# Graph attention layer on one core: values laid out by head, and the key tiles' shares turned by transposes and added by VectorE

## The chip, the cores and the metric

One core of a Trainium2 chip. The metric is device time in microseconds of one launch. The engines are TensorE (PE, with its weight loads shown apart as PEld), VectorE (DVE), ScalarE (ACT), GpSimd (POOL) and SyncE (SP), which here only issues DMAs. On-chip memory is SBUF, and PSUM holds what TensorE writes.

## The reference, cut to what matters

`x` has 4096 rows of 256, `adj` is 4096 x 4096 integers, there are 8 heads of 32 columns; everything is fp32.

```python
mask = adj.astype(f32) + eye(n)
q = (h @ Wq.T + bq).reshape(n, 8, 32)          # k and v alike
scores = einsum('nhd,mhd->hnm', q, k) / sqrt(32)
scores = where(mask[None] == 0, -1e9, scores)
attn = softmax(scores, axis=-1)
ctx = einsum('hnm,mhd->nhd', attn, v).reshape(n, 256)
h1 = layer_norm(h + ctx @ Wo.T + bo)
h2 = layer_norm(h1 + relu(h1 @ W1.T + b1) @ W2.T + b2)
```

## The kernel before

Three stages follow one another, each a block in which every engine has a list of its own: the projections (L155 to L441), the attention (L444 to L822) and the output projection with the feed-forward part (L825 on).

**Units.** The attention runs over 128 units. A unit is one head and two tiles of 128 queries (s = 0 and 1) against all 4096 keys. Four units, the heads of a group, share one pair of query tiles; 16 pairs are done for heads 0 to 3 (units 0 to 63), then the same 16 pairs again for heads 4 to 7 (units 64 to 127). Pairs are counted through, 0 to 31; pair p has units 4p to 4p + 3.

**What a unit does.** TensorE makes scores in four parts of 1024 keys for each of the two tiles (`score`, L600); VectorE adds the mask to a part, finds its maximum and puts it into SBUF (`mask_scores`, L740); `find_max` (L753) joins the maxima; ScalarE takes the exponential of half a row at a time (`exponent`, L711). TensorE transposes the exponentials, 64 transposes of 128x128 in 16 fills of four (`turn`, L618), and each fill goes to one of three PSUM banks and is copied to SBUF: three of every four by ScalarE (`copy`, L697), the third of every four by VectorE (`copy`, L761). A fill waits for the copy of the fill three before it.

**Weigh and fold.** `weigh` (L640) multiplies the turned exponentials with the values. In a chunk of 512 keys the four key tiles j go to four groups of 32 partitions of `ctx_ps`, so that after eight chunks the 128 partitions hold four shares that have still to be added, as columns for 256 queries. One unit later VectorE copies them to SBUF (`copy_ctx`, L785), and `fold_tiles` (L663) multiplies them by a matrix `fold` of four stacked 32x32 identities, which turns the columns into rows and adds the four shares in one product; the result lies in the second half of the bank `ctx_ps`, 32 columns for each head. `fold` is built at the start from the identity (L736). After the fourth head of a pair `normalize` (L791) multiplies the 256 columns by the inverse row sums into `ctx_rows`, and SyncE stores them (`store_pair`, L544).

**Order.** The orders of all engines are written out by hand, with v counting units: TensorE's at L677 (scores of unit v + 1 between the transposes of unit v, the fold of unit v - 1, then scores of v + 2, then weigh of v), ScalarE's at L723, VectorE's at L805. VectorE's list for one v ends with the copy of the last part, `find_max` of v + 1, `normalize` of v - 1 (every fourth time) and the first masking of v + 2.

**SyncE's queue.** SyncE issues in one order (L553): for every pair two times `load_tile` (L531: queries in four DMAs, then the diagonal piece and eight pieces of adjacency, each when GpSimd has used the piece two before), then `store_pair` of the pair two before. A pair's queries are loaded when the last scores of the pair two before are made (L535). At pair 16 (TURN), where heads 4 to 7 begin, four loads of keys (`load_k`, L516, four DMAs of 512 KB each) and four of values (`load_v`, L524) stand between them; each waits until its buffer was last used. The values of heads 4 to 7 wait in HBM in `v_late`, a row of 128 columns for each key, so that one head's load is made of strips of 32 columns (128 bytes). GpSimd turns adjacency into masks (`convert_tile`, L122).

What orders weigh before the change:

```python
if v > 0:
    pe.wait_ge(ctx_copied, v)
if v > 0 and v % GROUP == 0:
    pe.wait_ge(normed, v // GROUP)
```

## Time and profile before

| | us |
|---|---|
| median of three runs | 2375.76 (2371.97 to 2379.56) |
| the profiled execution | 2372.11 |
| its span, first to last instruction | 2370.4 |
| TensorE matmuls, busy | 2304.9 (97%) |
| ScalarE, busy | 1912.1 (81%) |
| VectorE, busy | 1817.4 (77%) |
| GpSimd, busy | 1075.3 (45%) |
| TensorE on the fold (512 matmuls, two passes a product) | 67.5, and 76.7 of weight loads beside it |
| DMA | 217.21 MB, 34,896 of 177,945 packets under 512 bytes |

Busy shares are means over the span. Matmuls overlap one another, so times from one start to the next say more than the length of one. The profiled execution is one run; the sum of a prediction is made against it and then set beside the median.

### The profile page before, as it was taken

How to read it: one execution, taken by the hardware profiler on the slowest of the kernel's cores; microseconds unless marked ns; L12 is line 12 of the kernel's file. 1: busy time of each engine (PE TensorE's matmuls, PEld its weight loads, DVE VectorE, ACT ScalarE, POOL GpSimd, SP SyncE). 2: the span in 40 equal slices, each digit the busy share in tenths (PEclk: the TensorE clock that was granted, in tenths of full speed). 3: DMA queues.
4: the chain of work that ended last, by engine and by line, in shares of the span. 5: the costliest groups of instructions: out<-in, count | busy, mean ns of one | idle time of the engine just before them, and what ended most of it. 6: DMA issues, size and time to landing. Idle time of an engine off the chain costs nothing. (4 is left out here: it accounts for less than half of the span.)

```text
span 2370.4 us, 51682 instructions
## 1 busy us (share of the span) xinstructions
PE 2304.9 (97%) x20336; PEld 1801.7 (76%) x20336; DVE 1817.4 (77%) x3636; ACT 1912.1 (81%) x2735; POOL 1075.3 (45%) x735
## 2 busy tenths in 40 slices
PE   7889999999999999999799999999999999989997
PEld 4568888888888888888588888888888888766665
DVE  2378888888888888888588888888888888635454
ACT  3269999999999999999699999999999999922221
POOL 5255555555555555542755555555555553000000
PEclk9989999999999999999899999999999999999999
DMA  8932222222333222248433222222322221301110
GB/s 247 309 91 84 84 86 86 85 86 86 86 85 86 86 86 85 86 110 172 118 90 86 81 84 83 86 86 85 86 83 84 81 86 50 92 21 54 54 35 18
DMA packets 177945, 217.21 MB, mean 92 GB/s; under 512 B 34896, under 2 KB 103760, under 8 KB 177200
## 3 DMA queue, kind: packets, MB, share of 16 engines
q1 hardware_dynamic: 175808, 207.82, 30.8%
q0 software_dynamic: 1904, 6.16, 0.9%
q8 instruction: 161, 2.64, 0.5%
q14 instruction: 72, 0.59, 0.1%
HBM read 182.46 MB, written 23.07 MB: 87 GB/s over the span
## 5 line engine op out<-in xcount | busy, mean ns | idle before, releaser
L747 DVE CUSTOM_DVE_ANT_0 exps<-score_ps,mask 128x1024 f32<-128x1024 f32 x1024 | 1227.5, 1218 | 63.6 <-POOLq L148 18.7
L140 POOL TENSOR_SCALAR mask<-adj_part 128x512 bf16<-128x512 int32 x512 | 980.1, 1924 | 278.4 <-DMA adj_part<-in_adj 261.2
L719 ACT ACTIVATE exps<-exps,neg_max 128x2048 f32<-128x2048 f32 x512 | 1021.7, 1999 | 23.6 <-DVE neg_max L758 23.6
L636 PE MATMUL turn_ps<-ident,exps 128*128 128x128 f32 x8192 | 1001.4, 275 | 4.3 <-ACT exps L719 2.5
L636 PEld LDWEIGHTS turn_ps<-ident,exps 128*128 128x128 f32 x8192 | 921.7, 142 | 82.3 <-ACT exps L719 4.1
L706 ACT ACTIVATE turned_sb<-turn_ps 128x512 f32<-128x512 f32 x1536 | 822.1, 598 | 131.2 <-PE turn_ps L636 131.2
L612 PE MATMUL score_ps<-k_stack,q_stack 128*128 128x512 f32 x2048 | 642.2, 425 | 26.4 <-DVE part_max L747 17.1
L656 PE MATMUL ctx_ps<-turned_sb,v_sb 128*32 128x256 f32 x8192 | 468.6, 381 | 0.0
L612 PEld LDWEIGHTS score_ps<-k_stack,q_stack 128*128 128x128 f32 x2048 | 338.9, 191 | 117.8 <-issue 61.1
L656 PEld LDWEIGHTS ctx_ps<-turned_sb,v_sb 128*32 128x32 f32 x8192 | 253.0, 110 | 200.6 <-issue 46.3
L768 DVE COPY turned_sb<-turn_ps 128x512 f32<-128x512 f32 x512 | 353.2, 690 | 39.3 <-PE turn_ps L636 11.2
L129 POOL TENSOR_SCALAR mask_diag<-adj_diag 128x128 bf16<-128x128 int32 x64 | 41.1, 643 | 594.9 <-DMA adj_diag<-in_adj 594.9
L789 DVE COPY ctx_cols<-ctx_ps 128x256 f32<-128x256 f32 x128 | 54.4, 425 | 214.2 <-PE ctx_ps L656 214.2
L969 PE MATMUL down_ps<-w_cols,hidden 128*128 128x256 f32 x512 | 112.0, 379 | 1.6 <-ACT hidden L1056 1.6
L958 PE MATMUL up_ps<-h_t,w_cols 128*128 128x512 f32 x256 | 112.0, 595 | 1.6 <-ACT h_t L1026 1.6
L969 PEld LDWEIGHTS down_ps<-w_cols,hidden 128*128 128x128 f32 x512 | 97.1, 190 | 16.3 <-ACT hidden L1056 3.2
L719 ACT ACTIVATION_READ_ACCUMULATOR exps<-exps,neg_max 128x1 f32 x512 | 99.5, 194 | 0.0
L1056 ACT ACTIVATE hidden<-up_ps,b_cols 128x512 f32<-128x512 f32 x64 | 44.0, 687 | 68.1 <-PE up_ps L958 68.1
L958 PEld LDWEIGHTS up_ps<-h_t,w_cols 128*128 128x128 f32 x256 | 48.0, 190 | 60.3 <-issue 59.2
L672 PEld LDWEIGHTS ctx_ps<-fold,ctx_cols 128*128 128x128 f32 x512 | 76.7, 190 | 11.7 <-DVE ctx_cols L789 1.0
L747 DVE DVE_READ_ACCUMULATOR2_ANT part_max<- 128x1 f32 x1024 | 85.0, 83 | 0.0
L1026 ACT ACTIVATE h_t<-c_turn_ps 128x512 f32<-128x512 f32 x16 | 8.7, 595 | 81.8 <-PE c_turn_ps L948 81.8
(77 smaller groups left out, 695.5 us busy)
## 6 DMA issues: line engine op xcount, KB each, us to landing
adj_part<-in_adj SPq DMA_DIRECT2D x496, 256.0 KB, 2.8
q_stack<-q_halves SPq DMA_DIRECT2D x256, 64.0 KB, 2.4
q_halves<-halves SPq DMA_DIRECT2D x16, 512.0 KB, 6.9
k_stack<-direct SPq DMA_DIRECT2D x64, 128.0 KB, 4.6
k_stack<-k_halves SPq DMA_DIRECT2D x16, 512.0 KB, 9.4
adj_part<-in_adj POOLq DMA_DIRECT2D x16, 256.0 KB, 5.6
x_rows<-in_x SPq DMA_DIRECT2D x8, 512.0 KB, 7.1
k_halves<-halves SPq DMA_DIRECT2D x8, 512.0 KB, 5.8
```

Of the source, the lines that this page charges most:

```text
L140: nc.gpsimd.tensor_scalar(mask[buf][:, c * CONV:(c + 1) * CONV], adj_part[c % 2][:, :], 0.0, MASKED, ALU.is_equal, ALU.mult).then_inc(adj_ ...
L612: last = nc.tensor.matmul(score_ps[s][:, c * BANK:(c + 1) * BANK], q_stack[pair_buf + s][:, h, :], k_stack[h][:, k * WIDE + c * BANK:k * W ...
L636: last = nc.tensor.transpose(turn_ps[n % TURN_BANKS][:, j * P:(j + 1) * P], part[:, kt * P:(kt + 1) * P], ident[:, :])
L656: last = nc.tensor.matmul(ctx_ps[j * DK:(j + 1) * DK, 0:PAIRED * P], v_sb[:, c * SUB + j, head * DK:(head + 1) * DK], turned_sb[c][:, j, : ...
L672: last = nc.tensor.matmul(ctx_ps[:, start:start + DK], ctx_cols[:, s * P:(s + 1) * P], fold[:, :], start=True, stop=True)
L706: nc.scalar.activation(turned_sb[c][:, :, s, :], turn_ps[fill_number(v, k, f) % TURN_BANKS][:, :].rearrange("p (j n) -> p j n", j=SUB), AC ...
L719: nc.scalar.activation(exps[s][:, cols], exps[s][:, cols], ACT.Exp, bias=neg_max[:, b, s:s + 1], scale=1.0, accum_out=half_sums[:, b, half ...
L747: nc.vector.tensor_tensor_reduce(out=exps[s][:, part_of(u, k)], in0=score_ps[s][:, :], in1=mask[u // GROUP % 2 * PAIRED + s][:, k * WIDE:( ...
L768: nc.vector.tensor_copy(turned_sb[c][:, :, s, :], turn_ps[fill_number(v, k, BY_DVE) % TURN_BANKS][:, :].rearrange("p (j n) -> p j n", j=SU ...
L789: nc.vector.tensor_copy(ctx_cols[:, :], ctx_ps[:, 0:PAIRED * P]).then_inc(ctx_copied, 1)
L958: last = nc.tensor.matmul(up_ps[m % 2][:, :], w1_cols[:, c, m * P:(m + 1) * P], h1_t[par][:, c, :], start=(c == 0), stop=(c == KB - 1))
L969: last = nc.tensor.matmul(down_ps[k][:, s * D:(s + 1) * D], hidden[:, m, (2 * k + s) * P:(2 * k + s + 1) * P], w2_cols[:, m, :], start=(m ...
```

## The change

The values get an axis for the head: `v_sb`, `v_staged` and `v_late` are laid out by head, key tile and column, so that one head's values of a partition lie in 4 KB without a break. The product with `fold` is replaced by two transposes for each unit (`turn_ctx`, at the same place in TensorE's order), after which the four shares lie beside each other in the free dimension of the second half of `ctx_ps`; a reduction on VectorE (`add_tiles`) adds them into `ctx_rows`. Weigh now waits for the reduction of the unit before it. The reduction of a pair's first unit waits for the stores of the pair before. The normalization is done in place in SBUF and moves behind the first masking of the unit after next. Two value loads are moved in SyncE's order.

```diff
-    v_late = nc.dram_tensor("v_late", (N, P), fp32, kind="Internal").ap()
+    v_late = nc.dram_tensor("v_late", (GROUP, P, TILES, DK), fp32, kind="Internal").ap()
...
-        v_sb = sb("v_sb", [P, TILES, P])
+        v_sb = sb("v_sb", [P, GROUP, TILES, DK])
...
-                return eng.dma_start(v_late[b * BANK:(b + 1) * BANK, :].rearrange("(s p) d -> p s d", p=P),
-                                     v_staged[:, b * SUB:(b + 1) * SUB, :])
+                return eng.dma_start(v_late[:, :, b * SUB:(b + 1) * SUB, :].rearrange("h p t d -> p h t d"),
+                                     v_staged[:, :, b * SUB:(b + 1) * SUB, :])
...
-                                    to[:, ds((2 * i + par) * SUB + 2 * k, 2), :],
-                                    v_ps[k][:, :].rearrange("p (s n) -> p s n", s=2)[:, :, g * P:(g + 1) * P],
-                                    bias_v[:, :, g * P:(g + 1) * P], ALU.add)
+                                    to[:, :, ds((2 * i + par) * SUB + 2 * k, 2), :].rearrange("p h s d -> p s h d"),
+                                    v_ps[k][:, :].rearrange("p (s g h d) -> p s g h d", s=2, g=GROUPS, h=GROUP)[:, :, g],
+                                    bias_v[:, :, g * P:(g + 1) * P].rearrange("p s (h d) -> p s h d", h=GROUP), ALU.add)
...
                     sp.wait_ge(weighed, HALF_UNITS - GROUP + h + 1)
-                    sp.dma_start(v_sb[:, :, h * DK:(h + 1) * DK],
-                                 v_late[:, h * DK:(h + 1) * DK].rearrange("(t p) d -> p t d", p=P)
-                                 ).then_inc(v_in[h], 16)
+                    sp.dma_start(v_sb[:, h, :, :], v_late[h]).then_inc(v_in[h], 16)
...
                     if pair == TURN + 1:
+                        load_v(2)
                         load_v(3)
                     load_tile(PAIRED * pair + 1)
                     if pair == TURN:
                         load_k(1)
-                        load_v(0)
                     store_pair(pair - 2)
                     if pair == TURN:
+                        load_v(0)
                         load_k(2)
                         load_v(1)
                         load_k(3)
-                        load_v(2)
...
                     if v > 0:
-                        pe.wait_ge(ctx_copied, v)
-                    if v > 0 and v % GROUP == 0:
-
-                        pe.wait_ge(normed, v // GROUP)
+
+                        pe.wait_ge(summed, v)
...
-                    for s in range(PAIRED):
-                        start = (PAIRED + s) * P + v % GROUP * DK
-                        last = nc.tensor.matmul(ctx_ps[:, start:start + DK],
-                                                ctx_cols[:, s * P:(s + 1) * P], fold[:, :], start=True, stop=True)
-                    last.then_inc(folded, 1)
+                    for s in range(PAIRED):
+                        last = nc.tensor.transpose(ctx_ps[:, (PAIRED + s) * P:(PAIRED + s + 1) * P],
+                                                   ctx_cols[:, s * P:(s + 1) * P], ident[:, :])
+                    last.then_inc(ctx_turned, 1)
...
+                def add_tiles(v):
+
+                    if not there(v):
+                        return
+                    dve.wait_ge(ctx_turned, v + 1)
+                    if v > 0 and v % GROUP == 0:
+                        dve.wait_ge(ctx_stored, 16 * PAIRED * (v // GROUP))
+                    nc.vector.tensor_reduce(ctx_rows[:, :, v % GROUP, :],
+                                            ctx_ps[:, PAIRED * P:2 * PAIRED * P].rearrange(
+                                                "p (s j d) -> p s d j", s=PAIRED, j=SUB),
+                                            AX.X, ALU.add).then_inc(summed, 1)
...
-                    dve.wait_ge(folded, v + 1)
+                    dve.wait_ge(summed, v + 1)
                     dve.wait_ge(inv_ready, v + 1)
-                    if v >= GROUP:
-                        dve.wait_ge(ctx_stored, 16 * PAIRED * (v // GROUP))
...
                     find_max(v + 1)
+                    add_tiles(v - 1)
+                    mask_scores(v + 2, 0, 0)
                     normalize(v - 1)
-                    mask_scores(v + 2, 0, 0)
```

The building of `fold` (four copies at the start of VectorE's list) goes too.

## Rows read from the trace of the kernel before

**Rows 1.** Timeline, TensorE, one unit: start us, length us, line, tiles, count

```profile
600.28 3.66 PE L656 MATMUL ctx_ps<-turned_sb,v_sb 128*32 128x256 f32 x64
...
607.92 0.71 PE L612 MATMUL score_ps<-k_stack,q_stack 128*128 128x512 f32 x2
...
610.10 1.17 PE L612 MATMUL score_ps<-k_stack,q_stack 128*128 128x512 f32 x4
...
611.11 3.35 PE L636 MATMUL turn_ps<-ident,exps 128*128 128x128 f32 x28
...
614.21 1.17 PE L612 MATMUL score_ps<-k_stack,q_stack 128*128 128x512 f32 x4
...
615.31 3.66 PE L656 MATMUL ctx_ps<-turned_sb,v_sb 128*32 128x256 f32 x64
```

**Rows 2.** The same unit, ScalarE and VectorE; in brackets the idle time before

```profile
607.33 1.57 ACT L706 ACTIVATE turned_sb<-turn_ps 128x512 f32<-128x512 f32 x3 [0.35 <-PE turn_ps L636]
...
610.76 1.58 ACT L706 ACTIVATE turned_sb<-turn_ps 128x512 f32<-128x512 f32 x3
...
614.06 0.69 DVE L768 COPY turned_sb<-turn_ps 128x512 f32<-128x512 f32 x1
...
614.66 0.15 DVE L758 TENSOR_REDUCE neg_max<-part_max 128x2 f32<-128x8 f32 x1
```

**Rows 3.** Timeline of the first unit, which has no fold: ScalarE, then TensorE

```profile
141.46 1.58 ACT L706 ACTIVATE turned_sb<-turn_ps 128x512 f32<-128x512 f32 x3 [0.26 <-PE turn_ps L636]
...
142.10 0.71 PE L612 MATMUL score_ps<-k_stack,q_stack 128*128 128x512 f32 x2
...
143.88 1.17 PE L612 MATMUL score_ps<-k_stack,q_stack 128*128 128x512 f32 x4
...
148.29 1.17 PE L612 MATMUL score_ps<-k_stack,q_stack 128*128 128x512 f32 x4
```

**Rows 4.** Groups by line: count, busy us, mean ns, idle before and its releaser

```profile
L799 DVE TENSOR_TENSOR ctx_rows_sb<-ctx_ps,inv_sum 128x256 f32<-128x256 f32 x32 | 13.3, 415 | 0.5 <-PE ctx_ps L672 0.5
```

**Rows 5.** The stall in the middle: waits (total, times, longest), TensorE's timeline, one window

```profile
DVE exps L747 <- POOLq L148: 18.7, 1, 18.7
...
1141.32 3.66 PE L656 MATMUL ctx_ps<-turned_sb,v_sb 128*32 128x256 f32 x64
1160.78 1.22 PE L612 MATMUL score_ps<-k_stack,q_stack 128*128 128x512 f32 x2 [15.80 <-DVE part_max L747]
...
1173.97 3.66 PE L656 MATMUL ctx_ps<-turned_sb,v_sb 128*32 128x256 f32 x64
...
1160.00:1175.00 15.00, 14.22 (x104) 12.39 (x108) 13.53 (x27) 9.67 (x15) 10.48 (x7) 0.85 0.38 110
```

**Rows 6.** Timeline of SyncE's issues in the middle: start us, length us

```profile
1069.56 1.84 SPq L521 DMA_DIRECT2D k_stack<-k_halves  x4
...
1071.99 12.77 SPq L548 DMA_DIRECT2D ctx_rows<-ctx_rows_sb  x2
...
1087.38 12.63 SPq L521 DMA_DIRECT2D k_stack<-k_halves  x4
...
1113.74 17.94 SPq L541 DMA_DIRECT2D adj_part<-in_adj  x8
```

**Rows 7.** Landings: queries behind the first keys, keys of 1069.56, all stores

```profile
DMA to landing us min/median/max: 9.9/10.2/10.9
...
DMA to landing us min/median/max: 6.2/9.1/12.4
...
DMA to landing us min/median/max: 1.5/2.5/13.8
```

**Rows 8.** An ordinary pair: queries, GpSimd's first step on the tile, the store

```profile
596.26 1.76 SPq L119 DMA_DIRECT2D q_stack<-q_halves  x4
...
600.09 0.64 POOL L129 TENSOR_SCALAR mask_diag<-adj_diag 128x128 bf16<-128x128 int32 x1 [14.90 <-DMA adj_diag<-in_adj]
...
638.61 0.91 SPq L548 DMA_DIRECT2D ctx_rows<-ctx_rows_sb  x2
```

More of the change, by code:

```diff
@@ L165, in build_gnn_layer @@
             halves = [[sb(f"halves{i}_{o}", [P, 2, BANK], fp32r) for o in range(1, 4)] for i in range(2)]
-            v_staged = sb("v_staged", [P, TILES, P])
+            v_staged = sb("v_staged", [P, GROUP, TILES, DK])
             direct = sb("direct", [P, 2, 2 * BANK], fp32r)
@@ L461, in build_gnn_layer @@
             inv_sum = sb("inv_sum", [P, PAIRED, GROUP])
-            fold = sb("fold", [P, DK])
             ctx_cols = sb("ctx_cols", [P, PAIRED * P])
@@ L481, in build_gnn_layer @@
             ctx_copied = sem("ctx_copied")
-            folded = sem("folded")
-            fold_made = sem("fold_made")
+            ctx_turned = sem("ctx_turned_b")
+            summed = sem("summed")
             sum_found = sem("sum_found")
@@ L657, in weigh @@
                                 ctx_ps[j * DK:(j + 1) * DK, 0:PAIRED * P],
-                                v_sb[:, c * SUB + j, head * DK:(head + 1) * DK],
+                                v_sb[:, head, c * SUB + j, :],
                                 turned_sb[c][:, j, :, :].rearrange("p s n -> p (s n)"),
@@ L684, in _ @@
                     score(v + 1, 2, 1)
-                    fold_tiles(v - 1)
+                    turn_ctx(v - 1)
                     turn(v, 1, 2, 3)
@@ L735, in _ @@
             def _(dve):
-                for j in range(GROUP):
-                    nc.vector.tensor_copy(fold[j * DK:(j + 1) * DK, :],
-                                          ident[j * DK:(j + 1) * DK, j * DK:(j + 1) * DK]).then_inc(fold_made, 1)
                 def mask_scores(u, k, s):
@@ L794, in normalize @@
                         return
-                    dve.wait_ge(folded, v + 1)
+                    dve.wait_ge(summed, v + 1)
                     dve.wait_ge(inv_ready, v + 1)
-                    if v >= GROUP:
-                        dve.wait_ge(ctx_stored, 16 * PAIRED * (v // GROUP))
-                    nc.vector.tensor_tensor(ctx_rows[:, :, :, :],
-                                            ctx_ps[:, PAIRED * P:2 * PAIRED * P].rearrange(
-                                                "p (s h d) -> p s h d", s=PAIRED, h=GROUP),
-                                            inv_sum[:, :, :].unsqueeze(3).to_broadcast([P, PAIRED, GROUP, DK]),
-                                            ALU.mult).then_inc(normed, 1)
+                    nc.vector.tensor_tensor(ctx_rows[:, :, :, :], ctx_rows[:, :, :, :],
+                                            inv_sum[:, :, :].unsqueeze(3).to_broadcast([P, PAIRED, GROUP, DK]), ALU.mult).then_inc(normed, 1)
                 for v in range(-2, UNITS + 1):
```

4 lines of the change are left out of this document (1 added, 3 removed).

## Prediction

> **What bounds the kernel now.** I read the 40 slices first: TensorE is busy in nearly all of them (the attention stage is most of the span), and one dip stands in the middle. The chain of waits covers only the feed-forward end, so the stage is read from the timeline. One unit (one head, two query tiles) starts its value matmuls (weigh, L656) at 600.28 and the next at 615.31 [rows 1]: 15.03 us, 128 times. TensorE looks full, but look at the 28 transposes from 611.11 to 614.21: they fill three banks that ScalarE must empty. ScalarE's copies start at 607.33, an exponential and three more copies follow without a pause, 610.76 + 1.58 = 612.34 [rows 2], and only then is there a bank for the next fill. The proof is the first unit, in which no previous unit exists and no fold runs. From ScalarE's first copy of that run to the end of the 28 transposes it takes 148.29 - 141.46 = 6.83 us [rows 3]; with the fold, 614.21 - 607.33 = 6.88 [rows 1, 2]. So the fold stands in TensorE's queue where TensorE would wait for ScalarE anyway.
>
> The dip is a stall of VectorE on a mask (18.7 us, GpSimd late). Unit 66 weighs at 1141.32 and unit 67 at 1173.97: 32.65 - 15.03 = 17.6 us lost, of which 15.80 is TensorE's gap and 1.8 what follows it at a granted clock of 0.85, part of it at 1.2 instead of 2.4 GHz [rows 5]. Why GpSimd is late stands in SyncE's queue: behind each late value load (strips of 128 bytes) an issue takes 12 us and more, so that the tile's adjacency starts at 1113.74 [rows 6].
>
> **The fold.** Without it, two scores and twelve transposes take 143.88 - 142.10 = 1.78 us [rows 3], with it 610.10 - 607.92 = 2.18 [rows 1]: 0.40 us a unit. Two transposes cost two of the 28 that take 3.10 us, 0.22. TensorE is given 0.18 us a unit. If that shortened the unit it would be 127 x 0.18 = 23 us; if ScalarE's banks hold the end where it is, at most the 0.05 between 6.88 and 6.83, or 6 us, and nothing at the low end. The row nearest to the question is the foldless unit, which measures the same chain, so I take 0.02, **-2.5 us**. The Trainium skill speaks against this part: "TensorE: Matmul & The Clock Gate", Part 4, gives a transpose about 275 ns in a kernel's context, by which two cost 0.55, more than the fold, +19 us in all. Here the 28 in 3.10 us show 0.11 for each in a row of them, and the row decides.
>
> **The sum on VectorE and the wait on it.** The reduction of 128x256 from PSUM has no row. The nearest is the normalization, which reads the same 256 columns of the same bank in 0.415 us [rows 4]; the reduction steps 32 columns from element to element, and twice the row, 0.83, is my upper bound; the row is the lower, since no fewer elements are read. I take the row: same engine, same bank, same count. It stands between the search for the maximum and the next masking. VectorE itself has room: it masks two parts ahead and then idles until weigh ends. But weigh now waits for it before its first matmul, and the last chunk's copy, the maximum and the reduction are in line ahead: 614.66 + 0.15 + 0.415 = 615.23, TensorE comes at 615.31 [rows 1, 2]. Cost nothing, 0.08 us to spare; from 0.50 us of reduction on every unit pays the excess. The work queued behind is the masking of the next unit, whose scores were made before weigh and which TensorE needs only after it. The normalization moves behind that masking, into the same idle time. At the very end the reduction is bare: **+0.4 us**.
>
> **The wait for the stores.** The reduction of a pair's first unit overwrites what the pair before stores, so it waits for that store one unit after its normalization; the normalization used to wait for it four units later. Ordinary pairs: SyncE starts the pair's queries at 596.26 and gets to the store at 638.61, 42.35 later; the second store is issued 0.5 later and lands 2.5 after that [rows 7, 8], and 0.5 goes to the reduction and the hop: 45.8. TensorE has weigh at 600.28, 4.0 after 596.26, and comes to the weigh concerned three units later: 49.1. Spare 3.3 us; nothing lost at the 29 ordinary stores that are waited for.
>
> **The middle.** Where the heads change from 0-3 to 4-7, SyncE's queue also holds four key loads (2 MB each) and four value loads. The values now lie 4 KB in a row for each partition, and two of the loads are moved. So no issue takes 12 us any more [rows 6], and I cost the four loads at nothing behind 2 MB of keys each; the old stall goes: **-17.6 us**, at best that and at least 0 if the issues still block. But the new wait catches two stores there.
> First, the store of pair 14. SyncE comes to it behind the key load that it issues at 1069.56, because a tile's adjacency stands before. Unit 61's weigh is due at 1141.32 - 5 x 15.03 = 1066.2 [rows 5]. A DMA behind such a load lands with it: the queries behind the first one took 9.9 to 10.9 us where a store takes 2.5, and this load's last piece, issued at 1071.0, landed 12.4 later, at 1083.4 [rows 7]. I take 1083.6, plus 0.5: weigh at 1084.1, **17.9 us late**. Bounds: 1074.4 if the store passes the keys (8.7 late), 1085.8 as before with the values ahead of it (1071.99 + 13.8, 20.1 late). TensorE stands as long as in the old stall, so I add its 1.8 for the slow restart: 19.7.
> Second, the store of pair 15. The next key load (unit 63's scores release it) stands ahead of the tile that stands ahead of this store. GpSimd begins a tile 3.8 us after its queries in an ordinary pair (600.09 - 596.26) [rows 8]; behind the keys it begins when they have landed, 1.4 + 12.4 + 0.7 = 14.5 after the first issue. That is 10.7 later, against 3.3 spare: **7.4 us late**. Bounds: 0, if only the issues cost (1.84 + 0.9), and 10. With a slow restart of 0 to 1.8, about 8.8. The masks of the following pair are then no cause of a wait: that store is issued after the last piece of their adjacency, and the first masking that needs them comes a unit after the weigh that the store holds.
> Middle: 19.7 + 8.8 - 17.6 = **+10.9**.
>
> **The rest.** The additions that write the values by head (32 of them) touch as many elements as before; they hide behind the projections' matmuls, and if strided writing doubled them bare it would be 32 x 0.415 = 13 us. The stores of the values keep 512-byte strips: nothing. The four copies that built the fold matrix go; they ran while the first scores were made.
>
> **Sum.** The profiled execution took 2372.1 us (span 2370.4): 2372.1 - 2.5 + 0.4 + 10.9 = 2380.9. The median of the three runs shown is 3.65 above that execution, so I predict 2384.6, 0.37% slower. 0.3%, about what a measurement of this kernel tells from no change, is 7.1 us.
>
> **Rivals.**
> A, the fold's 0.18 us comes through in full: for it, TensorE is the busiest engine; against it, the foldless unit. -23 in place of -2.5: 2364, faster. 10%.
> B, the reduction is slow. The Trainium skill, "SBUF — State Buffer", section "Door 1", says that PSUM has lines of 8 bytes and that patterns that don't run on slow matmuls significantly; no run here shows whether VectorE's reads suffer. As a mechanism of this kernel: each element lies 128 bytes from the last, and the reduction grows past the 0.50 us that weigh leaves it. At 0.83 weigh waits 0.33 us in each of 128 units, +42: 2427; at 0.62, +15: 2400. 12%.
> C, the store of pair 14 passes the keys: late by 8.7 + 1.8 instead of 19.7, 9.2 less: 2375, no change. Against it are the queries behind the first key load. 13%.
> D, the change doesn't shorten the queue: the value loads still block SyncE by 12 us each. Then the old stall's cause stays under the new ones, up to +17.6: 2402. Against it: only DMAs behind a 128-byte load show such issues. 5%.
> Forecast: 60%, its own range 2374 to 2394 (steady part 0 to -6, second stall 0 to 10 and its restart), two thirds of it above +0.3%.
>
> **Chances and range.** Slower: 40 of the 60, B and D, 57%. Same: 20 and C, 33%. Faster: A, 10%. The range reaches from 2368 (C with the steady part's full 6, and the upper side of A) to 2400 (B's nearer end); what it leaves out is most of A, half of B and half of D, and the tail of the forecast.
>
> **What would show it.** Right: units of 14.98 to 15.03 us outside the middle; a reduction of about 0.42 us and no TensorE gap before weigh of more than before; before weigh of unit 61 a wait of VectorE's reduction for the store of some 18 us, and of some 7 us at unit 65; the wait of 18.7 us on GpSimd gone. Wrong: units near 14.85 us (A), a wait on VectorE before each weigh (B), a store that lands 2.5 us after its issue behind the keys (C), issues of 12 us that remain (D). The prediction falls as a whole if ordinary pairs, too, wait for their stores: I found 3.3 us spare.

## The result and the profile after

The changed kernel takes 2381.16 us (median of 20 runs, 2376.66 to 2384.03) where the kernel before, run beside it, takes 2375.55 (20 runs, 2371.97 to 2380.91): ratio 1.0019, 95% interval 1.0012 to 1.0025. The medians differ by 5.6 us and the ratio makes 4.5: slower, clear of the noise, but by less than the prediction's own bound of 0.3%. So what came is its "same" (33%) and not its "slower" (57%); the forecast of 2384.6 had the direction and about twice the size. The profiled execution took 2381.54 us, its span is 2379.8.

**One unit.** The timeline of TensorE in the changed kernel for the stretch that [rows 1] shows of before (start us, length us, line, operation, count), then the rows of ScalarE and of VectorE in it that answer to [rows 2]:

```profile
606.01 3.66 PE L650 MATMUL ctx_ps<-turned_sb,v_sb 128*32 128x256 f32 x64
...
614.18 0.38 PE L662 MATMUL ctx_ps<-ident,ctx_cols 128*128 128x128 f32 x2
614.40 1.47 PE L632 MATMUL turn_ps<-ident,exps 128*128 128x128 f32 x12
...
616.65 3.47 PE L632 MATMUL turn_ps<-ident,exps 128*128 128x128 f32 x28
619.88 1.17 PE L608 MATMUL score_ps<-k_stack,q_stack 128*128 128x512 f32 x4
620.97 3.66 PE L650 MATMUL ctx_ps<-turned_sb,v_sb 128*32 128x256 f32 x64
```

```profile
613.04 1.58 ACT L696 ACTIVATE turned_sb<-turn_ps 128x512 f32<-128x512 f32 x3 [0.34 <-PE turn_ps L632]
...
620.39 0.41 DVE L784 TENSOR_REDUCE ctx_rows_sb<-ctx_ps 128x64 f32<-128x256 f32 x1
```

From weigh to weigh it is 620.97 - 606.01 = 14.96 us, where it was 15.03. The two transposes hold TensorE's queue for 614.40 - 614.18 = 0.22 us, 0.18 less than the fold; but the 28 transposes after them now take 619.88 - 616.65 = 3.23 instead of 3.10, so 0.13 of the 0.18 is waited away there; that TensorE waits there for banks that ScalarE empties is read from [rows 2]. The reduction ends at 620.80, and weigh starts at 620.97: nothing is lost there.

**The middle.** The waits that the change brought (total us, times, longest), and weigh after weigh on TensorE, units 28 and 29 first, then 60 to 62 and 64 to 66 (in brackets the idle time before, and what ended it):

```profile
DVE ctx_rows_sb L784 <- DMA ctx_rows<-ctx_rows_sb: 24.0, 3, 15.8
```

```profile
575.12 3.66 PE L650 MATMUL ctx_ps<-turned_sb,v_sb 128*32 128x256 f32 x64
591.04 3.66 PE L650 MATMUL ctx_ps<-turned_sb,v_sb 128*32 128x256 f32 x64 [0.89 <-DVE ctx_rows_sb L784]
...
1055.04 3.66 PE L650 MATMUL ctx_ps<-turned_sb,v_sb 128*32 128x256 f32 x64
1085.83 5.42 PE L650 MATMUL ctx_ps<-turned_sb,v_sb 128*32 128x256 f32 x64 [15.75 <-DVE ctx_rows_sb L784]
1102.54 3.66 PE L650 MATMUL ctx_ps<-turned_sb,v_sb 128*32 128x256 f32 x64
...
1132.46 3.66 PE L650 MATMUL ctx_ps<-turned_sb,v_sb 128*32 128x256 f32 x64
1154.53 5.20 PE L650 MATMUL ctx_ps<-turned_sb,v_sb 128*32 128x256 f32 x64 [7.04 <-DVE ctx_rows_sb L784]
1171.02 3.66 PE L650 MATMUL ctx_ps<-turned_sb,v_sb 128*32 128x256 f32 x64
```

Against units of 14.97 us, unit 61 comes 1085.83 - 1055.04 - 14.97 = 15.82 late and unit 62 another 1.74; unit 65 is 7.10 late and unit 66 another 1.52; unit 29, an ordinary one, 0.95. No wait for GpSimd's mask is left of [rows 5]. The middle loses 26.2 us where it lost 17.6.

SyncE's issues there, which answer to [rows 6]:

```profile
1071.60 1.86 SPq L519 DMA_DIRECT2D k_stack<-k_halves  x4
1073.51 1.16 SPq L544 DMA_DIRECT2D ctx_rows<-ctx_rows_sb  x2
...
1150.83 0.91 SPq L544 DMA_DIRECT2D ctx_rows<-ctx_rows_sb  x2
```

No issue takes 12 us any more. The store of pair 14 is issued at 1073.51, right behind the keys, and the reduction that waits for it starts at 1085.35, 11.8 us later; the store of pair 15, at 1150.83, lets its reduction go at 1154.05, 3.2 later. The Trainium skill, "DMA: Bandwidth & Descriptors", section "Queues, rings and completion order", says that each DMA engine takes up descriptors in the order of its ring. The two landings agree with it: the store of pair 14 landed 0.4 us after the keys in front of it (1085.25 and 1084.85).

**Where the 9.4 us between the two spans are.** First scores, first weigh and last weigh, of the kernel before:

```profile
122.55 2.04 PE L612 MATMUL score_ps<-k_stack,q_stack 128*128 128x512 f32 x4 [9.31 <-PEq L155]
...
149.39 3.66 PE L656 MATMUL ctx_ps<-turned_sb,v_sb 128*32 128x256 f32 x64
...
2074.58 3.66 PE L656 MATMUL ctx_ps<-turned_sb,v_sb 128*32 128x256 f32 x64
```

and of the changed kernel:

```profile
127.90 2.04 PE L608 MATMUL score_ps<-k_stack,q_stack 128*128 128x512 f32 x4 [9.15 <-PEq L155]
...
156.02 3.66 PE L650 MATMUL ctx_ps<-turned_sb,v_sb 128*32 128x256 f32 x64
...
2083.74 3.66 PE L650 MATMUL ctx_ps<-turned_sb,v_sb 128*32 128x256 f32 x64 [0.67 <-DVE ctx_rows_sb L784]
```

From the first weigh to the last it was 1925.19 us and is 1927.72, +2.5. The first unit, from first scores to first weigh, went from 26.84 to 28.12, +1.3; what follows the last weigh from 295.8 to 296.1. These make 4.1, near what the ratio shows. The other 5.35 lies in the projections, which end later in this profile. Single profiles differ by as much: in three of kernels with the fold the first scores start at 122.2, 122.6 and 127.3, in eleven with the transposes at 122.9 to 129.0. Whether a smaller part of it is the change's stays open.

### The profile page after: what moved, and what is told of

It is laid out like the page before. It is cut to its first block and busy times, and to the rows that moved or that the text cites. A ratio compares the mean times of both kernels' runs of the same rounds, so it can differ in the third digit from the quotient of the medians.

```text
span 2379.8 us, 51323 instructions
## 1 busy us (share of the span) xinstructions
PE 2303.1 (97%) x20080; PEld 1759.2 (74%) x20080; DVE 1840.7 (77%) x3760; ACT 1909.0 (80%) x2735; POOL 1075.9 (45%) x735
## 5 line engine op out<-in xcount | busy, mean ns | idle before, releaser
L733 DVE CUSTOM_DVE_ANT_0 exps<-score_ps,mask 128x1024 f32<-128x1024 f32 x1024 | 1228.8, 1216 | 26.8 <-PE score_ps L608 10.9
L632 PEld LDWEIGHTS turn_ps<-ident,exps 128*128 128x128 f32 x8192 | 900.5, 140 | 112.1 <-ACT exps L709 39.3
L608 PE MATMUL score_ps<-k_stack,q_stack 128*128 128x512 f32 x2048 | 641.4, 425 | 10.9 <-PEq L155 9.2
L784 DVE TENSOR_REDUCE ctx_rows_sb<-ctx_ps 128x64 f32<-128x256 f32 x128 | 53.1, 415 | 24.2 <-DMA ctx_rows<-ctx_rows_sb 24.0
```

Of the source, the lines that this page charges most:

```text
L608: last = nc.tensor.matmul(score_ps[s][:, c * BANK:(c + 1) * BANK], q_stack[pair_buf + s][:, h, :], k_stack[h][:, k * WIDE + c * BANK:k * W ...
L632: last = nc.tensor.transpose(turn_ps[n % TURN_BANKS][:, j * P:(j + 1) * P], part[:, kt * P:(kt + 1) * P], ident[:, :])
L733: nc.vector.tensor_tensor_reduce(out=exps[s][:, part_of(u, k)], in0=score_ps[s][:, :], in1=mask[u // GROUP % 2 * PAIRED + s][:, k * WIDE:( ...
L784: nc.vector.tensor_reduce(ctx_rows[:, :, v % GROUP, :], ctx_ps[:, PAIRED * P:2 * PAIRED * P].rearrange("p (s j d) -> p s d j", s=PAIRED, j ...
```

## Experiments

The question was what holds the middle: are the two late stores two separate waits of known size, or one crowded queue? And what sets a unit: TensorE, ScalarE, or the new reduction? Times of single kernels are medians beside the kernel before in the same session (2375.0 to 2376.7 us). "Late" is, as above, the time from weigh to weigh above the kernel's usual one; where two numbers are joined by a plus, the second is what the unit behind it loses.

**The layout alone.** The kernel before, with the values laid out by head and nothing else; fold, orders and waits as they were.

```diff
-        v_sb = sb("v_sb", [P, TILES, P])
+        v_sb = sb("v_sb", [P, GROUP, TILES, DK])
...
-                    sp.dma_start(v_sb[:, :, h * DK:(h + 1) * DK],
-                                 v_late[:, h * DK:(h + 1) * DK].rearrange("(t p) d -> p t d", p=P)
-                                 ).then_inc(v_in[h], 16)
+                    sp.dma_start(v_sb[:, h, :, :], v_late[h]).then_inc(v_in[h], 16)
...
```

> The kernel before with the values laid out by head and nothing else changed; the fold and its waits stay. My account: the value loads no longer hold SyncE for 12 us each, so the tile behind the third and fourth key load starts some 28 us earlier in SyncE's order, but its pieces still land behind 4 MB of keys; the mask of unit 68 is late by about 11 us instead of 18.7, and the kernel is faster by about 6 us (2369 to 2370). The unit stays at 15.03 us, and the projections keep their length. Rival (the layout makes the projections longer: the first weigh came 6.6 us later in the changed kernel's profile): first weigh near 156 us instead of 149.4, and the gain in the middle is eaten, no change.

2372.62 us, ratio 0.9991 (0.9981 to 1.0000): 2 to 3 us where I had expected 6, at the edge of the noise. The longest wait of VectorE on GpSimd, and the first tile of adjacency behind the keys:

```profile
DVE exps L745 <- POOLq L148: 13.4, 1, 13.4
...
1087.25 38.83 SPq L539 DMA_DIRECT2D adj_part<-in_adj  x8
```

18.7 us of [rows 5] became 13.4, where I had expected 11. So the loads in strips of 128 bytes were the smaller part of the old stall; that the rest is the place of the 8 MB of keys in the queue is shown further down, by the kernel that keeps the fold. The adjacency starts at 1087 now and not at 1114 [rows 6], but its eight pieces take 38.8 us behind them. The projections' additions, which now write by head, cost as before (0.42 us each), and the first weigh comes at 149.05 us, so the rival, longer projections, doesn't show.

**The store ahead of the keys.** The changed kernel; the store of pair 14 goes ahead of the second key load.

```diff
-                    if pair == TURN:
-                        load_k(1)
                     store_pair(pair - 2)
                     if pair == TURN:
+                        load_k(1)
                         load_v(0)
```

> The changed kernel with the store of pair 14 issued before the second key load instead of behind it. My account: that store lands 2.5 us after its issue, so unit 61 weighs about 5 us late instead of 15.8; but what SyncE reaches next hangs on 6 MB of keys in its queue, so the store of pair 15 comes hardly earlier, and unit 65 weighs about 15 us late instead of 7.1. Together 3 us less than now. Rival (the two waits are independent): the second stays at 7 to 9 us and the kernel gains 11 to 13 us.

2379.88 us (one run). The two waits, and weigh of units 61 and 65:

```profile
DVE ctx_rows_sb L783 <- DMA ctx_rows<-ctx_rows_sb: 20.3, 2, 15.8
...
1071.91 6.49 PE L649 MATMUL ctx_ps<-turned_sb,v_sb 128*32 128x256 f32 x64 [4.45 <-DVE ctx_rows_sb L783]
...
1150.37 6.52 PE L649 MATMUL ctx_ps<-turned_sb,v_sb 128*32 128x256 f32 x64 [15.68 <-DVE ctx_rows_sb L783]
```

The first wait fell from 15.8 to 4.5, and the second rose from 7.1 to 15.8: 25.9 us in all with what the units behind lose, where it was 26.2; both waits are as I had expected (5 and 15). Here the store was issued at 1067.90 and the weigh that hangs on it starts 4.0 us later, instead of 1085.83 - 1073.51 = 12.3: the landing behind the keys is shown. But what unit 61 gains, unit 65 pays.

**All stores earlier.** Each store goes ahead of the last two adjacency pieces of the tile that it stood behind.

```diff
                     for c in range(CONVS):
+                        if c == 6 and ready is not None:
+                            store_pair(ready)
                         sp.wait_ge(adj_used, CONVS * t + c - 1)
...
-                    load_tile(PAIRED * pair + 1)
+                    load_tile(PAIRED * pair + 1, pair - 2)
...
-                    store_pair(pair - 2)
```

> The changed kernel with each pair's store issued before the last two pieces of adjacency of the tile in front of it. My account: no wait at unit 61 (the store lands about 2 us ahead of it), ordinary pairs lose nothing and gain spare time; but the store of pair 15 still stands behind two tiles and the last keys, and unit 65 weighs about 18 us late. Middle about 20 us in all instead of 26, the kernel at about 2375. Rival (independent waits): no wait at unit 61, at most 7 us at unit 65, about 2360.

2370.97 us (one run; expected about 2375, and the rival 2360). As expected, nothing is late at unit 61, nor at an ordinary unit; unit 65 is 18.03 + 2.28 late:

```profile
DVE ctx_rows_sb L785 <- DMA ctx_rows<-ctx_rows_sb: 18.0, 1, 18.0
```

**The first sum in a tile of its own.** SyncE's order stays as changed; the wait moves to the pair's second unit, 15 us later.

```diff
+                    if v > GROUP and v % GROUP == 1:
+                        dve.wait_ge(ctx_stored, 16 * PAIRED * (v // GROUP))
                     if v > 0 and v % GROUP == 0:
-                        dve.wait_ge(ctx_stored, 16 * PAIRED * (v // GROUP))
-                    nc.vector.tensor_reduce(ctx_rows[:, :, v % GROUP, :],
+                        dve.wait_ge(normed, 2 * (v // GROUP))
+                    nc.vector.tensor_reduce(first_sum[:, :, :] if v % GROUP == 0 else ctx_rows[:, :, v % GROUP, :],
...
```

> The changed kernel, SyncE's order untouched, in which the sum of a pair's first unit goes into a tile of its own, so that the wait for the stores of the pair before falls on the second unit, 15 us later; the normalization reads the first head from that tile, in two instructions. My theory: the two waits in the middle are the stores' lateness against a weigh that was due too soon, so 15 us more room leave 15.8 - 15.0 = 0.8 us of the first and nothing of the second, nor of the 0.95 us of unit 29. Then the masks of the pair after, which those waits covered, come late as in the kernel with the layout alone (13.3 us at unit 67): in all 26.2 + 0.95 - 0.8 - 13.3 = 13 us less, about 2368 us. Rivals: the masks aren't late with this order of loads, and all 26 us go, 2356; or each later wait grows back, since SyncE's queue runs on TensorE's progress, and 10 us or more stay at units 62 or 66, 2375 and above.

2363.45 us, ratio 0.9947 (0.9931 to 0.9962), where I had expected 2368.

```profile
DVE ctx_rows_sb L787 <- DMA ctx_rows<-ctx_rows_sb: 8.0, 1, 8.0
DVE exps L734 <- POOLq L148: 1.5, 1, 1.5
...
1149.67 5.39 PE L651 MATMUL ctx_ps<-turned_sb,v_sb 128*32 128x256 f32 x64 [7.90 <-DVE ctx_rows_sb L787]
...
1146.09 0.91 SPq L545 DMA_DIRECT2D ctx_rows<-ctx_rows_sb  x2
```

The first wait and that of unit 29 are gone, as my theory said, and 9.7 us stay in the middle, less than its 14; but not where it put them. Unit 66 waits 8.0 us for a store that my theory had in time, and the mask hardly at all. The rival by which later waits grow back had the mechanism. Its time, 2375 and above, was wrong. Three kernels say the same (changed, store ahead of the keys, and this one): SyncE comes to the store of pair 15 at 1150.83, 1146.73 and 1146.09 us, 994.8, 992.4 and 992.0 after their first weighs (156.02, 154.38 and 154.14), whether TensorE has stood for 17.6, 7.4 or 0 us by then. So a stop of 17.6 us moves the store by no more than 2.8. What paces it is in the main SyncE's own queue: 8 MB of keys and the adjacency of two tiles behind them. TensorE either waits at unit 61 or comes early to unit 65.

**Keys between the adjacency pieces.** The stores early as in the third experiment, and three of the four key loads cut into quarters, each behind one adjacency piece.

```diff
+                        if c < len(parts):
+                            key_part(*parts[c])
...
-                    load_tile(PAIRED * pair)
-                    if pair == TURN:
-                        load_k(0)
+                    load_tile(PAIRED * pair, None, [(3, r) for r in range(STACK)] if pair == TURN + 1 else ())
...
+                              [(h, r) for h in range(2) for r in range(STACK)] if pair == TURN else ())
...
```

> As the kernel with the early stores, and the key loads cut up: the four DMAs of a head's keys are issued one after each piece of adjacency (heads 4 and 5 in the second tile of pair 16, head 7 in the first tile of pair 17), head 6 where SyncE waits for the scores of unit 63. My account: a piece of adjacency then waits behind 512 KB and not behind 2 MB, both tiles of pair 17 are converted before about 1125 us, no wait at units 61, 65 and 68 above 2 us; the kernel at about 2354, faster than both. Rival (the 8 MB of keys cost GpSimd their time wherever they stand): a wait of 10 us or more at unit 65 or 68 remains, about 2365.

2367.79 us, ratio 0.9958 (0.9945 to 0.9972). Units 61 and 65 are 3.48 + 1.69 and 3.95 + 1.45 late: better by 15.6 us than the changed kernel, but I had expected no wait above 2 us and 2354 us. The stores go at 1065.13 and 1134.58. The first lands at 1072.08, 6.9 us after its issue, among the quarters of keys; the second after 3.0.

**Two stores two pieces sooner.**

```diff
-                        if c == 6 and ready is not None:
+                        if ready is not None and c == (4 if ready in (TURN - 2, TURN - 1) else 6):
```

> The version with the key loads cut up among the adjacency pieces, and in it the stores of pairs 14 and 15 issued two adjacency pieces earlier than the other stores. My theory: what is left of the two waits (3.48 us at unit 61, 3.95 at unit 65, with 1.69 and 1.45 behind them) is only the place of the two stores in SyncE's queue; two pieces earlier is about 4 us earlier, so no wait of more than 1 us is left before the weighs of units 61 and 65, and about 10 us go: 2357 us, faster than the kernel before by 0.75%. Rival: the stores are slow to land because DMA is full of keys there, wherever they are issued; then 3 us and more remain at each, and the time stays near 2367.

2364.96 us, ratio 0.9949 (0.9931 to 0.9968): 2.8 us less than in the previous experiment, where I had expected 10. Unit 61 waits no more (store at 1055.42). Unit 65 is 6.95 + 2.85 late:

```profile
1130.88 0.92 SPq L554 DMA_DIRECT2D ctx_rows<-ctx_rows_sb  x2
...
1134.41 6.50 PE L655 MATMUL ctx_ps<-turned_sb,v_sb 128*32 128x256 f32 x64 [6.87 <-DVE ctx_rows_sb L789]
```

The store came 3.7 us sooner, but the weigh was due 6.7 sooner (1127.5 instead of 1134.2), since nothing held unit 61. Part of both numbers, 1.4 us, is only the earlier start of the attention in this profile (first weigh at 154.75 instead of 156.19). The rival, a slow landing, fails here: the weigh starts 3.5 us after the issue. At unit 61 it doesn't fail: the store of pair 14 lands at 1064.14, 8.7 us after its issue among the keys, and is in time only because it was issued so early. In the previous experiment, with a landing of 3 us, the same store would have been in time for unit 61 (1065.13 + 3.0 against a weigh due at 1069.2), so that wait was the landing, not the place alone. At unit 65 I had priced the move as if the due time stood still, the same mistake as in the prediction.

**The store of pair 15 ahead of the tile.**

```diff
                     if pair == TURN + 1:
+                        store_pair(pair - 2)
                         load_v(2)
...
-                    load_tile(PAIRED * pair + 1, pair - 2,
+                    load_tile(PAIRED * pair + 1, None if pair == TURN + 1 else pair - 2,
```

> The version before (key loads cut up among the adjacency pieces, store of pair 14 two pieces sooner), with the store of pair 15 put ahead of the last two value loads and of tile 35, where SyncE stood at 1116.7 us, in place of behind four of that tile's pieces (1130.9). My theory: the wait of 6.95 us that stayed before the weigh of unit 65, and the 2.85 behind it, are the place of this store in the queue and nothing else. It is ready at about 1114 and would be issued at 1117, land by 1120, and weigh wants it at 1127: no wait in the middle above 1 us, about 2355 us, faster than the kernel before by 0.8%. Rival: the store lands late wherever it is issued, since the keys' bytes fill the DMA; then 3 us or more stay at unit 65.

2356.14 us, ratio 0.9917 (0.9901 to 0.9933): the time is as expected (2355), and it is faster than both kernels.

```profile
1118.79 1.05 SPq L554 DMA_DIRECT2D ctx_rows<-ctx_rows_sb  x2
...
1114.18 3.66 PE L656 MATMUL ctx_ps<-turned_sb,v_sb 128*32 128x256 f32 x64
1129.14 3.66 PE L656 MATMUL ctx_ps<-turned_sb,v_sb 128*32 128x256 f32 x64
...
DVE exps L739 <- POOLq L148: 4.4, 1, 4.4
```

Weigh of unit 65 follows that of unit 64 after 14.96 us. What stays is 2.35 us at unit 67, where VectorE waits 4.4 us for the mask; I had expected no wait above 1 us.

**The fold kept, with this order of SyncE.** The kernel before with the layout and with SyncE's order of the last experiment.

```diff
                     if pair == TURN + 1:
+                        store_pair(pair - 2)
+                        load_v(2)
                         load_v(3)
...
-                        load_k(1)
...
-                        load_k(3)
-                        load_v(2)
```

> The kernel before (with the fold product) with two things alone: the values laid out by head, and SyncE's order of the version beside it (keys cut up, stores early). My theory: of the old stall, 13.3 us with the layout alone, nothing is left, since its cause is the keys in SyncE's queue: 2372.6 - 13.3 = 2359 us, units of 15.03. The version beside it, with transposes and reduction, is then faster by its 0.06 us a unit (7.6 us) less what it loses in the first unit (1.5) and at the end (0.3): about 5 us. Rival: GpSimd is late whatever the order, and 5 us or more of the old stall remain.

2363.66 us, ratio 0.9947 (0.9934 to 0.9960). Units of 15.03, 1.64 us late at unit 67 (VectorE waits 3.9 for the mask instead of 13.4). So the old stall, too, was the order of SyncE's queue, the place of the keys above all (the run moves stores and value loads with them); my sum was 4.7 us too low, of which 1.6 is this rest. Against this kernel, the transposes and the reduction are worth 2363.66 - 2356.14 = 7.5 us, when no store holds them up. I had expected 5. The two intervals leave this uncertain by some 5 us; the units alone, 0.063 us shorter, make 8.

**One transpose, four transposes.** The changed kernel with half of the transposes of the shares (from unit 1 on the second query tile's shares are left out), and with each transpose done twice (`turn_ctx`), one edit each.

```diff
-                    for s in range(PAIRED):
+                    for s in range(PAIRED if v == 0 else 1):
...
-                    for s in range(PAIRED):
+                    for s in (0, 1, 0, 1):
```

> The changed kernel, in which from unit 1 on only the first of the two transposes of the shares is done (the second tile's context is left out). It gives TensorE 0.11 us a unit. My theory: ScalarE's emptying of the three banks holds the end of the 28 transposes, so that most of what is given is waited away; the change gave 0.18 and 0.06 came through, a third, so 0.11 gives 0.01 to 0.04 here: a unit of 14.93 to 14.97 us against 14.97. Rival: TensorE is the bound and the 0.11 comes through: 14.86 us a unit, 14 us less in all.

> The changed kernel with each of the two transposes done twice, into the same place: TensorE has 0.44 us in place of 0.22, slightly above the fold's 0.40. My theory: the load at this place in TensorE's queue is what sets the unit, weakly: 15.03 to 15.05 us a unit, as before the change. Rival: what is added is paid in full: 15.19 us a unit, +28 us in all. If the unit stays at 14.97, the steady gain isn't the transposes' at all but another part's.

2379.97 and 2392.23 us (one run each). With one, weigh to weigh and the chain behind ScalarE's first copy:

```profile
600.24 3.66 PE L650 MATMUL ctx_ps<-turned_sb,v_sb 128*32 128x256 f32 x64
607.27 1.58 ACT L696 ACTIVATE turned_sb<-turn_ps 128x512 f32<-128x512 f32 x3 [0.34 <-PE turn_ps L632]
...
614.10 1.17 PE L608 MATMUL score_ps<-k_stack,q_stack 128*128 128x512 f32 x4
615.19 3.66 PE L650 MATMUL ctx_ps<-turned_sb,v_sb 128*32 128x256 f32 x64
```

With four:

```profile
607.84 3.66 PE L650 MATMUL ctx_ps<-turned_sb,v_sb 128*32 128x256 f32 x64
...
614.88 1.57 ACT L696 ACTIVATE turned_sb<-turn_ps 128x512 f32<-128x512 f32 x3 [0.33 <-PE turn_ps L632]
...
621.80 1.17 PE L608 MATMUL score_ps<-k_stack,q_stack 128*128 128x512 f32 x4
622.90 3.66 PE L650 MATMUL ctx_ps<-turned_sb,v_sb 128*32 128x256 f32 x64
```

From ScalarE's first copy to the end of the 28 transposes: 614.10 - 607.27 = 6.83 us with one, 619.88 - 613.04 = 6.84 with two, 6.88 with the fold [rows 1, 2], 621.80 - 614.88 = 6.92 with four, and 6.83 with nothing there [rows 3]. The usual unit is 14.97, 14.97, 15.03 and 15.06. So there is a floor: the fold stood 0.06 above it, the two transposes stand on it, and taking one more away gives nothing. Both runs are as I had expected (14.93 to 14.97 and 15.03 to 15.05), the second but for 0.01. That ScalarE sets the floor is read from the timeline, in which the banks wait for its copies [rows 2]; no run changes ScalarE's time.

**The sum twice.**

```diff
...
+                    nc.vector.tensor_reduce(again[:, :, :],
+                                            ctx_ps[:, PAIRED * P:2 * PAIRED * P].rearrange(
+                                                "p (s j d) -> p s d j", s=PAIRED, j=SUB),
+                                            AX.X, ALU.add)
```

> The changed kernel with the reduction of the shares done twice in each unit, first into a tile that nobody reads. It costs VectorE 0.41 us more a unit, before weigh. My theory: the reduction ends some 0.1 us before TensorE comes to weigh, so that beyond this every unit pays: 15.2 to 15.3 us a unit, +30 to +40 us in all, and a wait of TensorE for the reduction before each weigh. Rival: weigh isn't held by VectorE, which has room elsewhere; the unit stays at 14.97.

2403.66 us (one run).

```profile
608.57 3.66 PE L651 MATMUL ctx_ps<-turned_sb,v_sb 128*32 128x256 f32 x64
...
622.94 0.41 DVE L785 TENSOR_REDUCE again<-ctx_ps 128x64 f32<-128x256 f32 x1
623.27 0.41 DVE L789 TENSOR_REDUCE ctx_rows_sb<-ctx_ps 128x64 f32<-128x256 f32 x1
623.74 3.66 PE L651 MATMUL ctx_ps<-turned_sb,v_sb 128*32 128x256 f32 x64
```

A unit takes 15.17 us: the second reduction starts 0.33 after the first, and 0.20 of it is paid. Weigh had 0.13 us to spare, and from there on each unit pays, which is the mechanism of rival B; the cost came out just below what I expected (15.2 to 15.3, and 30 us or more in all; it is 22.5 above the changed kernel, and 127 x 0.20 = 25).

**The copies kept.** The version with the store of pair 15 ahead, and in it the four copies that built the fold matrix, at the start of VectorE's list; nobody reads the matrix.

```diff
...
+                for j in range(GROUP):
+                    nc.vector.tensor_copy(fold[j * DK:(j + 1) * DK, :],
+                                          ident[j * DK:(j + 1) * DK, j * DK:(j + 1) * DK])
```

> The same as the first of these three, and the four copies that built the fold matrix are left where they stood, at the start of VectorE's list; nobody reads the matrix. With them, two profiles show 26.83 and 26.84 us from the first score to the first weigh; without them eight show 27.25 to 28.83, on average 28.4, with the first masking 1.77 us after the first scores began in place of 1.37 and transposes at the lower clock. My theory: the copies rouse VectorE before the first scores are there, and leaving them out costs the 0.4 us and, through the clock, about 1.5 in all: 26.8 us here, and the time 1.5 us less than that of the first of the three. Rival: the difference is another of the profiles' (when the projections end); then 28 us and more also with the copies.

2357.28 us, ratio 0.9911 (0.9896 to 0.9926): the same as without them, where I had expected 1.5 us less. Its first scores and first masking, and its first weigh:

```profile
125.12 2.05 PE L615 MATMUL score_ps<-k_stack,q_stack 128*128 128x512 f32 x4 [9.34 <-PEq L155]
...
126.48 1.23 DVE L744 CUSTOM_DVE_ANT_0 exps<-score_ps,mask 128x1024 f32<-128x1024 f32 x1 [0.36 <-PE score_ps L615]
...
151.96 3.66 PE L657 MATMUL ctx_ps<-turned_sb,v_sb 128*32 128x256 f32 x64
```

The first masking starts 1.36 us after the first scores, as in all four profiles that have the copies; in the ten without them it is 1.77 to 1.80. So 0.4 us are the copies'. The rest isn't: with the copies the first unit took 26.83, 26.84, 26.84 here and 28.15 (in the kernel with the fold kept), without them 27.25 and 27.26, and 28.1 to 28.8 eight times. The long ones have transposes at half clock: in the changed kernel the granted clock from 144.0 to 146.0 us is 0.50, 1.2 GHz, and in the kernel before, at the same transposes (138.3 to 139.3), 1.00, 2.4 GHz. Why one start gets the one and another the other stays open; the 1.5 us that I put on the copies is not shown. Nor do the equal times show that the copies cost nothing: this profile's first weigh is 4.25 us earlier than that of the kernel without them (156.21), but unit 67 is 6.9 us late instead of 2.4, since VectorE waits 6.6 us for the mask, and the last weigh comes at 2059.5 against 2059.3. Here the head start was lost again in the middle.

The stalls of the middle side by side (us; absolute times move by up to 7 with the end of the projections; blank where no weigh waits for these stores; the times of the store ahead of the keys and of all stores earlier are single runs):

| kernel | store of pair 14 | late at unit 61 | store of pair 15 | late at unit 65 | late at unit 67 | time |
|---|---|---|---|---|---|---|
| before | | | | | 17.6 | 2375.6 |
| layout alone | | | | | 13.3 | 2372.6 |
| changed | 1073.5 | 15.8 + 1.7 | 1150.8 | 7.1 + 1.5 | 0 | 2381.2 |
| store ahead of the keys | 1067.9 | 4.5 + 2.8 | 1146.7 | 15.8 + 2.8 | 0 | 2379.9 |
| all stores earlier | 1060.8 | 0 | 1138.9 | 18.0 + 2.3 | 0 | 2371.0 |
| first sum apart | 1070.1 | 0 | 1146.1 | 8.0 at unit 66 | 1.7 | 2363.5 |
| keys between | 1065.1 | 3.5 + 1.7 | 1134.6 | 4.0 + 1.5 | 0 | 2367.8 |
| two stores sooner | 1055.4 | 0 | 1130.9 | 7.0 + 2.9 | 0 | 2365.0 |
| store of pair 15 ahead | 1056.5 | 0 | 1118.8 | 0 | 2.4 | 2356.1 |
| fold kept, same order | | | | | 1.6 | 2363.7 |
| copies kept | 1052.2 | 0 | 1115.4 | 0 | 6.9 | 2357.3 |

The lateness of unit 67 comes with a wait of VectorE for the mask; with the first sum apart that wait is only 1.5 us, and part of the 1.7 is what unit 66's stop leaves behind. A whole second tile for the rows, which would take the wait four units away as before the change, wasn't tried: it needs 1024 bytes in each partition, and the kernel's other tiles don't leave that much of SBUF.

## Why the prediction was right in direction and too high

**The fold: mechanism right, size too small.** Forecast -2.5 us, taken from a range of 0 to -6; measured 127 x 0.063 = -8.0 us (15.029 to 14.966 us, the means of the ordinary units), outside that range, with units just below the 14.98 to 15.03 that I gave as a sign of being right. [rows 3] nearly had it: 6.88 with the fold and 6.83 without. The step that failed is the choice of 0.02 inside these 0.05. The foldless unit measures the floor itself, so a load that is below the floor's slack gives the whole difference, and there was no reason for less. Rival A (the 0.18 in full) falls: 0.06 came through, and halving the transposes gave nothing more. The Trainium skill ("TensorE: Matmul & The Clock Gate", Part 4) gives some 275 ns for a transpose. The trace agrees on the length of one, 271 ns, but not with the price of 0.55 for two that I worked out from it: the second starts 0.11 after the first, and the pair holds the queue for 0.22.

**The reduction: right.** Its group, and the one of the transposes (busy us, mean ns of one; idle before):

```profile
L784 DVE TENSOR_REDUCE ctx_rows_sb<-ctx_ps 128x64 f32<-128x256 f32 x128 | 53.1, 415 | 24.2 <-DMA ctx_rows<-ctx_rows_sb 24.0 <-PE ctx_ps L662 0.3
L662 PE MATMUL ctx_ps<-ident,ctx_cols 128*128 128x128 f32 x256 | 48.7, 271 | 0.5 <-DVE ctx_cols L775 0.5
```

415 ns, to the nanosecond the mean of [rows 4], the lower bound that I took. Rival B had the mechanism right, as the sum done twice shows (0.13 us to spare where I read 0.08), and the length of the reduction wrong. The lines of 8 bytes that the Trainium skill speaks of ("SBUF — State Buffer", "Door 1") did not show for VectorE's reads, 128 bytes apart.

**Ordinary stores: right for 28 of 29.** I found 3.3 us spare and said that the prediction falls as a whole if ordinary pairs wait; unit 29 was 0.95 late. SyncE issued its store in good time:

```profile
585.40 0.91 SPq L544 DMA_DIRECT2D ctx_rows<-ctx_rows_sb  x2
```

That is 5.6 us ahead of the weigh at 591.04; the other 28 ordinary stores were issued 4.5 us or more ahead, and nothing waited for them. But this store landed 5.06 us after its issue, the others after 2.0 to 3.4, and the reduction, due at about 589.6, started at 590.56. So the step that was short is the landing, 3.0 us in my sum. In the kernel with one transpose, unit 77 is 1.1 us late by another store that took 5.0. Why one store lands so late stays open. The spare time that I had read from one pair was 0.9 to 3.7 us for the others, the last aside.

**The first stall: right.** Forecast 17.9 + 1.8, measured 15.82 + 1.74. The store did land with the keys (11.8 us after its issue; rival C, 2.5, falls). It was issued 3.5 us after unit 61's weigh was due (1055.04 + 14.97 = 1070.01), where I had put it 5.2 after.

**The second stall: right in size by luck, wrong in make.** Forecast 7.4 + 1.4, measured 7.10 + 1.52. But I added it to the first as if the two were independent. They aren't: the experiments that took away the first made the second grow to 15.8 and 18.0. My step began at the key load that unit 63's scores release, as if TensorE set the pace. Behind a first stall of 17.6 us that is so; without it the keys and the adjacency in the queue set it, and the price would have been too low.

**The old stall: right.** It is gone from the changed kernel, -17.6, and rival D falls with the issues of 12 us. But the reason was only half right: with the layout alone 13.3 us of it remain, and in the changed kernel they lie under the two new waits. That is argued: no run takes both waits away and leaves the keys in a row.

**What I put at nothing.** The four copies: the first unit is 1.3 us longer, 0.4 of it theirs. The end: forecast +0.4, measured +1.2. In the last two units TensorE makes no scores and is early, so that weigh waits 0.74 and 0.67 us for the reduction; before, unit 126 came 0.9 us early; and what follows the last weigh is 0.3 longer.

The sum again, with what was measured: -8.0 for the units (forecast -2.5), +8.6 for the middle (+10.9), +0.95 for unit 29 (0), +1.3 for the first unit (0), +1.2 for the end (+0.4): 4.05 us for a forecast of 8.8, where the ratio shows 4.5 and the medians 5.6. Of the terms that I had priced, the units and the middle alone make +0.6; 3.5 us of the 4.05 come from the three places where I had nothing or next to nothing. So that the direction came out is in good part luck.

## What to carry to other kernels

When a buffer is reused sooner, the wait isn't priced by the transfer but by the place of its issue in the queue and by what the DMA engines still have in front of it, and every such wait in a stretch hangs on the same queue: take one away and see when the next is due before counting the gain (here 26.2 us of waits became 25.9 by a move that took 11 off the first). An operation that seems to run on the busiest engine may stand on another engine's floor: a stretch of the trace without it measures that floor, and the difference is the gain, neither more nor less (0.05 to 0.06 us a unit here).

## What the hardware showed that I had not expected

A reduction on VectorE over four PSUM elements 128 bytes apart takes 415 ns for 128x256, as long as a contiguous reading of the same bank. A pair's store (two DMAs of 64 KB) issued behind 2 MB of keys has landed 11.7 us after its issue, one among quarters of such loads after 7 to 9.5, an ordinary one after 2.0 to 3.4 (28 of 29 in the changed kernel; the other took 5.1). A first masking that is VectorE's first instruction of the stage starts 0.4 us later than one behind four small copies (1.77 instead of 1.36 us after the scores began). After a stop of 15.8 us TensorE's next 64 value matmuls took 5.42 us instead of 3.66 at a granted clock of 0.66, part of it at 1.2 instead of 2.4 GHz, and 1.74 us of it showed in the unit behind.
